# Norm scalings moved from VectorE to ScalarE, the tail written into the engines' orders, the last gates by halves

## Chip, cores and metric
One core of one Trainium2 chip (trn2). The metric is the device time of one launch in microseconds; the kernel before is given by the median of three runs, and one execution was taken by the profiler.

## The reference, cut to what matters
Four sequences (B = 4) of 512 positions, 128 features, 16 heads of 8. A block of two halves with adaptive layer norms. The second half is not an ordinary FFN: it is an LSTM-like scan over the four sequences, so batch b's gates need the state that batch b-1 left, and the outputs of all four need the last state.

```python
h = _layernorm(x) * (1 + ca) + sa
x = x + ga * attention(h, WQ, WK, WV, WO)      # causal, fp32, row maximum subtracted
h = _layernorm(x) * (1 + cb) + sb
def step(c, xt):                               # xt: batch t of h, c: [512, 128]
    ft = sigmoid(xt @ wf.T + c @ uf.T + bf)
    it = sigmoid(xt @ wi.T + c @ ui.T + bi)
    gt = tanh(xt @ wc.T + c @ uc.T + bc)
    return ft * c + it * gt, None
c_final, _ = lax.scan(step, c0, h)
x = x + gb * tanh(einsum('tbi,oi->tbo', h, wo) + c_final @ uo.T + bo)
```

## The kernel before
The work of attention is cut into 16 groups (4 batches by 4 groups of 4 heads). A group has ten banks of scores, each bank 512 columns wide and made of one or two causal strips, and goes through them twice. The first pass finds the row maxima: TensorE writes a bank (`max`, L812; L794 for group 0), VectorE takes the maximum of each strip (L592) into `negm`; three banks (`ps_max`) go round. The maxima are split into bf16 parts (`max_parts`, L372 to L375, on GpSimd), transposed (`maxT`, L884), copied by ScalarE and stored by DMA as rows of the stacked Q, so that the second pass subtracts them within the product. The second pass: TensorE writes a bank (`exp`, L827, two banks `ps_exp`), ScalarE makes the exponential (L412), GpSimd zeroes the blocks above the diagonal (`mask`, L383), and TensorE multiplies with V in four banks of fp32 products (`pv`, L846) into `ps_out`. ScalarE copies `ps_out` (`out_copy`, L423), TensorE transposes it (`outT`), VectorE divides by the sums (`norm`), then come `attnT` (L894), `wo` (L900) and VectorE's residual addition (L670).

Each of the eight layer norms has statistics on VectorE (L634, L637), `rstd` on GpSimd (L334, L341), a scaling of four 128x128 tiles on VectorE (`apply1`, `apply2`, L646; the last norm L712), four transposes (L756) and a ScalarE pass with scale and shift (L473, L505). The projections of q, k and v stand in L875 and L880; q and k are split into three bf16 parts (ScalarE, then VectorE's L654, then ScalarE and GpSimd) and stacked by DMA. Gates (`gate_f`, `gate_i`, `gate_c`) are one product with the state (L906) and one with the input (L910) into a shared bank, a tanh on ScalarE (L399), and `forget` (L561) and `state` (L566, L569) on VectorE.

What sets the order around the change: each engine executes in order, and four written lists (`PE_ORDER`, `ACT_ORDER`, `DVE_ORDER`, `POOL_ORDER`) say in which order each one runs the tokens; `exp*2` is two banks. Semaphores link the lists. The shared banks (`ps_shared`, two) are taken in turns in the order of the tokens of `SHARED` in `PE_ORDER`. `NORMS` is the order of the statistics, `SCALED_BY_ACT` the norms whose scaling stands in `ACT_ORDER`; for these GpSimd also makes `shift` (L336, L338). In the kernel before, `ACT_ORDER` has none. `REPEATS` says which maxima banks TensorE computes once or twice more with the same result; `FILL` and `WARM` are more such fillers.

Before the last maximum (bank 159), `PE_ORDER` of the kernel before has 144 exp banks, 53 pv and three gates; after it come 16 exp banks, gates of batch 1 and 2 and the rest of pv. VectorE's list has two `stat2`, two `apply2` and three `wo` before it. Behind the written orders, code outside of them runs batch 3's tail: the last attention output by halves (`HALVES`, 256 columns each; L520, L933, L689, L940, L525, L946, L699, L703, L390, L712, L955, L528), the gates with the state (L921), the gates with the input (L960), the output with the input (L927), a tanh for each gate (the third by halves), the last state by halves, and eight pieces (half by batch): the output with the state (L977), a tanh (L538), the scaling by the gate (L727), two transposes (L982), the addition (L733) and the DMA out (L307). In that tail ScalarE copies `ps_out` only after all tokens of `ACT_ORDER`, `gate_i` of batch 2 among them.

SP's queue loads the inputs; x of batch 1 is its sixth DMA (L279). ScalarE's queue has the second half of batch 0's x (L402) and `c` (L403).

## Time and profile before

| | us |
|---|---|
| median of 3 runs | 201.52 (200.41 to 202.09) |
| profiled execution, its own time | 199.95 |
| its span | 198.2 |
| TensorE, VectorE, ScalarE, GpSimd busy | 182.0, 165.8, 130.5, 83.4 |
| granted TensorE clock, mean | 1.00 |

The span runs from the first to the last instruction that the profile shows; some 1.75 us of the execution's own time lie outside of it. Each engine's busy time is the union of its instructions. A product's record holds its drain, so TensorE reads busier than it is. "PE ps_max L812" names an engine, the tile it writes and the line. In the rows, PE is TensorE, PEld its weight loads, DVE VectorE, ACT ScalarE, POOL GpSimd; a q behind the name is the queue of that engine. A group's row has the count, then busy us and mean ns of one, then the idle time before them with what ended it.

### The profile page before, as it was taken

The numbers are of one execution on the slowest core, as the hardware profiler recorded it, in microseconds if no ns is written. First come the engines' busy times: TensorE is split into PE (matmuls) and PEld (weight loads), VectorE is DVE, ScalarE is ACT, GpSimd is POOL, SyncE is SP. The second block draws the span as 40 slices with busy tenths as digits, with TensorE's granted clock in tenths as the row PEclk, the third lists the DMA queues.
The fourth block names the chain that finished last, engine by engine and source line by source line (L and its number), as shares of the span: only waits on it lengthen the run. The fifth ranks groups of instructions, "written<-read, shape, count | busy, mean of one in ns | idle before, by whom it ended". The sixth has DMA issues, their size and how long they took to land.

```text
span 198.2 us, 4503 instructions
## 1 busy us (share of the span) xinstructions
PE 182.0 (92%) x1457; PEld 86.9 (44%) x1458; DVE 165.8 (84%) x682; ACT 130.5 (66%) x260; POOL 83.4 (42%) x201
## 2 busy tenths in 40 slices
PE   6899979988999999989999999999999899968993
PEld 6745345424333442324344344344343334346871
DVE  2689999999999999999999999999899163146374
ACT  4454166858787768588769779888879577230551
POOL 5640106586153845167336346264562645004000
PEclk9999999999999999999999999999999999999999
DMA  5814273222000222200023220000000000000016
GB/s 156 215 44 156 96 225 85 92 83 87 6 0 12 70 82 96 85 2 0 6 81 107 85 69 3 2 2 6 2 2 3 4 0 3 0 0 2 0 29 186
DMA packets 14176, 10.83 MB, mean 55 GB/s; under 512 B 3068, under 2 KB 13820, under 8 KB 14076
## 3 DMA queue, kind: packets, MB, share of 16 engines
q1 hardware_dynamic: 12552, 9.94, 16.5%
q10 hardware_dynamic: 1600, 0.59, 1.2%
q8 instruction: 12, 0.20, 0.4%
q14 instruction: 12, 0.10, 0.2%
HBM read 2.36 MB, written 1.05 MB: 17 GB/s over the span
## 4 chain that ended last, share of the span: by engine, by line
PE 50%; DVE 32%; ACT 6%; issue 5%; POOL 2%; DMA 1%; ACTq 1%; POOLq 0%; DVEq 0%
DVE ps_max L592 19%; PE ps_out L846 10%; PE ps_max L812 9%; PE ps_exp L827 8%; ACT Pr L412 4%; DVE negm L592 4%; PE ps_shared L910 3%; PE ps_shared L906 3%; PE ps_max L794 3%; DVE z_sb L646 2%; PE ps_shared L875 2%; PE ps_shared L880 2%; DMA x_sb<-in_x 1%; PE ps_max L960 1%; PE ps_shared L756 1%
## 5 line engine op out<-in xcount | busy, mean ns | idle before, releaser
L592 DVE CUSTOM_DVE_ANT_0 ps_max<-ps_max,mask 128x512 f32<-128x512 f32 (+3 forms) x256 | 116.3, 523 | 1.9 <-PE ps_max L812 1.7
L412 ACT ACTIVATE Pr<-ps_exp 128x512 f32<-128x512 f32 x160 | 88.3, 599 | 26.8 <-PE ps_exp L827 25.8
L383 POOL TENSOR_SCALAR_AFFINE_SELECT Pr<-Pr 128x256 f32<-128x256 f32 (+1 forms) x96 | 44.6, 495 | 42.9 <-ACT Pr L412 40.0
L812 PE MATMUL ps_max<-Kst,Qst 64*128 64x384 bf16 (+3 forms) x300 | 53.3, 300 | 3.3 <-DVE negm L592 2.8
L827 PE MATMUL ps_exp<-Qst,Kst 64*128 64x128 bf16 (+3 forms) x256 | 49.9, 300 | 2.6 <-ACT Pr L412 2.1
L846 PE MATMUL ps_out<-Pr,Vst 128*18 128x128 f32 (+3 forms) x512 | 43.8, 437 | 0.3 <-issue 0.3
L592 DVE DVE_READ_ACCUMULATOR2_ANT negm<- 128x1 f32 x256 | 35.4, 138 | 0.0
L827 PEld LDWEIGHTS ps_exp<-Qst,Kst 64*128 64x128 bf16 x256 | 15.9, 94 | 34.1 <-ACT Pr L412 23.6
L812 PEld LDWEIGHTS ps_max<-Kst,Qst 64*128 64x128 bf16 x300 | 19.2, 94 | 24.2 <-DVE negm L592 15.9
L372 POOL CAST mparts<-negm 128x16 bf16<-128x16 f32 x16 | 3.5, 218 | 33.5 <-DVE negm L592 33.5
L846 PEld LDWEIGHTS ps_out<-Pr,Vst 128*18 128x18 f32 x512 | 10.2, 96 | 16.2 <-issue 14.3
L561 DVE SCALAR_TENSOR_TENSOR fc<-gates,state 128x512 f32<-128x512 f32 x4 | 3.0, 748 | 11.0 <-ACT gates L399 11.0
L478 ACT ACTIVATE parts_sb<-ps_shared 128x512 bf16<-128x512 f32 x8 | 4.8, 599 | 11.1 <-PE ps_shared L875 10.2
L646 DVE TENSOR_SCALAR z_sb<-x_sb,meanvar,rstd 128x128 f32<-128x128 f32 x28 | 9.3, 394 | 2.8 <-POOL rstd L341 2.8
L910 PE MATMUL ps_shared<-h2T,ffn_wT 128*128 128x512 f32 x18 | 9.4, 602 | 0.2 <-ACT h2T L505 0.2
L634 DVE BATCH_NORM_STATS2 stats<-x_sb 128x6 f32<-128x128 f32 x28 | 6.1, 276 | 3.7 <-DMA x_sb<-in_x 3.7
L875 PE MATMUL ps_shared<-hT,w_qkv 128*128 128x512 f32 x16 | 8.8, 632 | 0.2 <-DVE rem L654 0.2
L794 PE MATMUL ps_max<-k_first,q_first 32*128 32x512 f32 (+3 forms) x32 | 8.0, 464 | 0.1
L341 POOL TENSOR_TENSOR rstd<-rstd,m_half 128x4 f32<-128x4 f32 x7 | 7.3, 1047 | 0.6
L359 POOL TENSOR_TENSOR parts_sb<-rem,parts_sb 128x512 bf16<-128x512 f32 x6 | 6.9, 1155 | 0.2 <-ACT parts_sb L428 0.2
L762 PE MATMUL ps_out<-ident 128*128 128x128 f32 x28 | 5.3, 358 | 1.6 <-POOL ident L323 1.6
L906 PE MATMUL ps_shared<-state,ffn_wT 128*128 128x512 f32 x12 | 6.5, 627 | 0.0
(148 smaller groups left out, 213.4 us busy)
## 6 DMA issues: line engine op xcount, KB each, us to landing
Qst<-parts_sb SPq DMA_DIRECT2D x47, 64.0 KB, 2.3
Kst<-parts_sb SPq DMA_DIRECT2D x45, 64.0 KB, 2.1
out<-Pr SPq DMA_DIRECT2D x8, 128.0 KB, 2.0
x_sb<-in_x SPq DMA_DIRECT2D x3, 256.0 KB, 4.4
ffn_wT<-in_ffn SPq DMA_DIRECT2D x1, 512.0 KB, 3.9
wmod_sb<-in_wmod SPq DMA_DIRECT2D x1, 256.0 KB, 4.2
Qst<-Qst SPq DMA_DIRECT2D x2, 128.0 KB, 2.5
Kst<-Kst SPq DMA_DIRECT2D x2, 128.0 KB, 2.6
```

What stands on the lines that cost most here:

```text
L341: nc.gpsimd.tensor_tensor(out=rstd[:, m % 2, 1], in0=rstd[:, m % 2, 0], in1=m_half[:], op=ALU.pow).then_inc(ln_rstd, 1)
L383: last = nc.gpsimd.affine_select(out=blocks, in_=blocks, compare_op=ALU.is_ge, fill=0.0, base=0, pattern=[[0, blocks.shape[1]], [1, P]], c ...
L412: nc.scalar.activation(Pr[:, g % 2, k], ps_exp[n % 2][:], ACT.Exp, scale=SCALE).then_inc(exp_drained, 1)
L592: last = nc.vector.tensor_tensor_reduce(out=pb[:, c0:c0 + w], in0=pb[:, c0:c0 + w], in1=mask[:, S - w:S], scale=-1.0, scalar=-MASKED, op0= ...
L646: nc.vector.tensor_scalar(z_sb[:, m % 2, i], src[:, n, i], meanvar[:, m % 2, i, 0:1], rstd[:, m % 2, 1, i:i + 1], ALU.subtract, ALU.mult). ...
L794: last = nc.tensor.matmul(pb[:, c0:c0 + w], q_first[rows, P * i:P * (i + 1)], k_first[rows, 0:w], start=True, stop=True)
L812: last = nc.tensor.matmul(pb[:, c0:c0 + w], Qst[head_rows(h), b % 2, (h0 + h) // 2, P * i:P * (i + 1)], Kst[head_rows(h), b % 2, (h0 + h) ...
L827: last = nc.tensor.matmul(ps_exp[n % 2][:, c0:c0 + w], Kst[head_rows(h), b % 2, (h0 + h) // 2, P * j:P * (j + 1)], Qst[head_rows(h), b % 2 ...
L846: last = nc.tensor.matmul(ps_out[CW * x:CW * x + 2 * VW, P * j:S], v, Pr[:, g % 2, bk, c0:c0 + S - P * j], start=gg == 0 and j == 0, stop= ...
L875: fills(nc.tensor.matmul(pb[:], w_qkv[:, "qk".index(kind)], hT[:, n % 2], start=True, stop=True))
L906: nc.tensor.matmul(pb[:], ffn_wT[:, 4 + i], state2[:], start=True, stop=False)
L910: fills(nc.tensor.matmul(pb[:], ffn_wT[:, i], h2T[:, n], start=n == 0, stop=True))
```

## The change
1. Six of the eight norm scalings (`apply1` of batches 1 to 3, `apply2` of batches 0 to 2) stand in ScalarE's order instead of VectorE's. Batch 0's first and batch 3's last stay on VectorE. GpSimd makes `shift` for the six.
2. x of batch 1 is loaded by ScalarE's queue (third) instead of SP's. Its statistics stand before batch 0's scaling on VectorE.
3. All four orders are rewritten, and with them REPEATS (30 repeated banks instead of 39). Before the last maximum there are now 140 exp banks, 52 pv and two gates; VectorE has two `wo` before it. q's first product comes before k's.
4. The split of the last group's maxima is on VectorE.
5. Batch 2's gates (`late_f`, `late_i`, `late_c`) are made in the maxima banks, which are free by then; one stands before the last four pv, two behind.
6. The tail of batch 3 stands in the orders as `last_...` tokens. ScalarE copies the last attention output right behind the last pv. Batch 3's gates take the state whole (`gate_s`) and the input by halves (`gate_h`), each half with its own tanh, forget and state.
7. The output's product with the input is 512 wide for batches 0 to 2 (`out_h`). The pieces are transposed into halves of the three maxima banks (`turned`), three pieces behind (`LAG`) instead of two.

```diff
-REPEATS = {10: 2, 11: 2, 12: 1, 13: 1, 21: 1, 22: 2, 23: 2, 24: 2, 25: 2, 26: 2, 27: 2, 28: 2, 29: 1, 30: 1, 31: 1, 32: 1,
-           38: 1, 39: 1, 40: 1, 41: 1, 42: 1, 60: 2, 61: 2, 62: 2, 63: 2, 81: 1}
+REPEATS = {10: 2, 11: 2, 12: 1, 13: 1, 17: 1, 18: 2, 19: 2, 20: 2, 21: 2, 22: 1, 23: 1, 25: 1, 26: 1, 27: 1, 28: 1, 29: 1, 30: 1, 31: 1, 56: 1, 57: 1, 58: 1, 71: 1, 80: 1, 81: 1}
...
 PE_ORDER = order("""
...
-attnT gate_i exp max exp max wo exp*2 pv max exp*2 lnT2 pv exp*2 pv*2 maxT exp*2 gate_f gate_c exp*2 gate_i exp*2 pv exp*2
-lnT2 pv exp*2 outT pv*2 exp*2 gate_c gate_f pv*4 gate_i
...
+pv*3 exp max*2 exp lnT2 exp max*2 exp attnT gate_i exp*2 wo maxT exp pv exp*2 pv*3 exp*2 gate_f exp*2 gate_c exp*2 gate_i
+exp*2 pv exp*2 lnT2 pv exp*2 pv*2 exp*2 late_i outT pv*4 late_f last_outT late_c last_outT last_attnT out_h last_attnT
+last_wo out_h last_wo gate_s*2 out_h last_lnT gate_s gate_h last_lnT gate_h*2 out_h gate_h*2 out_h gate_h
 """)
 ACT_ORDER = order("""
...
+silu ones_k lnT1 apply1 q q0 mid_q k mid_k load lnT1 k maxT mid_k diag q v exp*4 mid_q bias exp maxT exp*11 maxT exp v exp*3
+apply1 exp*3 lnT1 exp*3 maxT exp*2 k exp*2 out_copy exp*2 q exp mid_k exp*2 maxT exp mid_q exp*6 apply1 outT exp*4 maxT exp
...
+exp*2 attnT exp*2 apply2 exp*6 maxT exp*2 outT exp out_copy exp lnT2 exp*2 outT apply2 exp gate_c exp*2 maxT exp*2 gate_f
+exp*2 lnT2 exp*2 attnT gate_i exp*5 maxT exp*2 out_copy exp gate_f exp apply2 exp*2 gate_c exp*2 gate_i exp*2 lnT2 exp*4
+last_out late_i last_out outT late_f late_c last_attnT*2 last_lnT last_gate last_lnT last_gate*5
 """, {"apply1": 1})
 DVE_ORDER = order("""
-stat1 silu apply1 mod stat1 mod2 q k0 apply1 lo_q k max*2 lo_k max*11 q max*3 k max*17 stat1 max*9 apply1 max*10 q max*5 k
-max*5 stat1 max ga max apply1 max*9 k max*13 q max*21 norm max*25 wo max norm max*9 stat2 max*2 wo max*2 apply2 max*6 norm
-max*2 stat2 max*3 apply2 max wo max*2 forget state forget stat2 apply2 state norm forget state
-""")
+stat1 silu stat1 apply1 mod mod2 q k0 lo_q k max*2 lo_k max*10 k max*5 q max*16 stat1 max*11 stat1 max*4 k max*3 q max*11 ga
+max*14 k max*17 q max*12 norm max*23 norm max*3 wo max*3 stat2 max*6 wo max*5 stat2 max*9 norm max*6 max_parts forget state
+wo stat2 forget state norm last_norm forget last_norm state last_x*2 last_z*2 last_forget last_state last_forget last_state
+""", {"max_parts": G - 1})
 POOL_ORDER = order("""
...
+rstd1*2 consts v_clear max_parts lo_k max_parts lo_q mask*2 max_parts mask halve_u rstd1 mask max_parts mask*2 max_parts mask
...
-        ps_piece = [*ps_exp, ps_out, *ps_half, *ps_max]
+        ps_h = [[*ps_exp, ps_out, ps_half[c]] for c in range(2)]
...
+        def turned(k):
+
+            return ps_max[k % 3][:, HALVES[k // 3 % 2][0]]
...
-            sp.dma_start(x_sb[:, 1], x[1].rearrange("(i p) d -> p i d", p=P)).then_inc(x_in[1], 16)
...
+            act.dma_start(x_sb[:, 1], x[1].rearrange("(i p) d -> p i d", p=P)).then_inc(x_in[1], 16)
...
+                if kind in LATE:
+                    i = LATE.index(kind)
+                    act.wait_ge(late_filled[i], 1)
+                    act.wait_ge(state_ready, B - 1)
+                    tanh_gate(gates[:, i], ps_gate[i][:], i).then_inc(late_drained[i], 1)
...
+                if kind == "last_gate":
+                    half, i = divmod(n, 3)
+                    act.wait_ge(state_ready, B)
+                    act.wait_ge(gate_filled, n + 1)
+                    cols = HALVES[half][0]
+                    tanh_gate(gates[:, i, cols], ps_gate[i][:, cols], i).then_inc(gate_ready, 1)
...
-            act.wait_ge(state_ready, B)
-            for i in range(3):
-                act.wait_ge(gate_filled, i + 1)
-                for cols in [slice(0, S)] if i < 2 else [cols for cols, _ in HALVES]:
-                    tanh_gate(gates[:, i, cols], ps_gate[i][:, cols], i).then_inc(gate_ready, 1)
...
+                elif kind == "max_parts":
+
+                    dve.wait_ge(max_drained, NBANK * (n + 1))
+                    wait_filled(dve, "maxT", n - 2)
+                    dve.wait_ge(max_split, n)
...
+                if kind in LATE:
+                    i = LATE.index(kind)
+                    pe.wait_ge(max_drained, NBANK * G)
+                    pe.wait_ge(state_ready, B - 1)
+                    nc.tensor.matmul(ps_gate[i][:], ffn_wT[:, 4 + i], state2[:], start=True, stop=False)
+                    wait_drained(pe, "lnT2", B - 2)
+                    nc.tensor.matmul(ps_gate[i][:], ffn_wT[:, i], h2T[:, B - 2], start=False, stop=True).then_inc(late_filled[i], 1)
+                    continue
...
+                if kind == "gate_h":
+                    c, i = divmod(n, 3)
+                    cols = HALVES[c][0]
+                    pe.wait_ge(last_h2T, c + 1)
+                    if c:
+                        pe.wait_ge(gate_ready, i + 1)
+                    nc.tensor.matmul(ps_gate[i][:, cols], ffn_wT[:, i], h2T[:, B - 1, cols], start=False, stop=True,
+                                     skip_group_check=True).then_inc(gate_filled, 1)
+                    continue
...
-            for k in range(len(pieces) + 2):
+            for k in range(len(pieces) + LAG):
                 if k < len(pieces):
                     c, t = pieces[k]
                     cols = HALVES[c][0]
                     if t == 0:
                         pe.wait_ge(state_ready, B + c + 1)
+                    if c:
+                        pe.wait_ge(h_ready, t + 1)
+                    nc.tensor.matmul(ps_h[c][t][:, cols], ffn_wT[:, 7], state2[:, cols], start=False, stop=True,
+                                     skip_group_check=True).then_inc(h_filled, 1)
```

## Rows read from the trace of the kernel before
**Rows 1.** The page: busy time and share of each engine.
```profile
PE 182.0 (92%) x1457; PEld 86.9 (44%) x1458; DVE 165.8 (84%) x682; ACT 130.5 (66%) x260; POOL 83.4 (42%) x201
```
**Rows 2.** Groups of VectorE from 14.3 to 152.5 us.
```profile
L592 DVE CUSTOM_DVE_ANT_0 ps_max<-ps_max,mask 128x512 f32<-128x512 f32 (+3 forms) x256 | 116.3, 523 | 1.9 <-PE ps_max L812 1.7
...
L646 DVE TENSOR_SCALAR z_sb<-x_sb,meanvar,rstd 128x128 f32<-128x128 f32 x16 | 5.9, 433 | 0.0
...
L670 DVE TENSOR_TENSOR x_sb<-ps_shared,x_sb 128x512 f32<-128x512 f32 x3 | 2.1, 684 | 0.0
```
**Rows 3.** Stretches: length, busy PE, PEld, DVE, ACT, POOL, granted clock, DMA share, GB/s.
```profile
14.30:152.50 138.20, 131.27 (x1167) 56.33 (x1167) 136.07 (x579) 103.13 (x210) 63.96 (x160) 1.00 0.18 56
...
120.00:150.60 30.60, 30.19 (x284) 13.06 (x286) 29.94 (x128) 26.04 (x53) 15.50 (x40) 1.00 0.01 3
150.60:166.20 15.60, 14.66 (x110) 5.66 (x109) 8.54 (x28) 11.66 (x23) 8.15 (x15) 1.00 0.01 1
166.20:189.80 23.60, 20.92 (x112) 13.64 (x110) 9.56 (x33) 7.91 (x17) 3.34 (x7) 1.00 0.00 1
```
**Rows 4.** Groups of ScalarE by form, whole span.
```profile
L412 ACT ACTIVATE Pr<-ps_exp 128x512 f32<-128x512 f32 x160 | 88.3, 599 | 26.8 <-PE ps_exp L827 25.8 <-PE ps_out L846 0.3
...
L473 ACT ACTIVATE hT<-ps_shared,mod 128x512 f32<-128x512 f32 x4 | 3.1, 773 | 1.7 <-PE ps_shared L756 1.7
...
L528 ACT ACTIVATE h2T<-ps_shared,mod 128x256 f32<-128x256 f32 x2 | 1.1, 564 | 5.1 <-PE ps_shared L955 5.1
```
**Rows 5.** The start in order of time: start us, us, engine, line.
```profile
1.34 0.48 ACTq L403 DMA_DIRECT2D c_cols<-in_c  x1
...
3.21 0.44 SPq L279 DMA_DIRECT2D x_sb<-in_x  x1
...
6.36 1.12 DVE L646 TENSOR_SCALAR z_sb<-x_sb,meanvar,rstd 128x128 f32<-128x128 f32 x4 [1.32 <-POOL rstd L341]
...
7.78 0.87 DVE L634 BATCH_NORM_STATS2 stats<-x_sb 128x6 f32<-128x128 f32 x4 [0.17 <-DMA x_sb<-in_x]
...
12.06 1.11 DVE L646 TENSOR_SCALAR z_sb<-x_sb,meanvar,rstd 128x128 f32<-128x128 f32 x4
...
14.30 0.69 DVE L592 CUSTOM_DVE_ANT_0 ps_max<-ps_max,mask 128x512 f32<-128x512 f32 x1
```
**Rows 6.** Groups of TensorE from 150.6 to 166.2 us.
```profile
L846 PE MATMUL ps_out<-Pr,Vst 128*18 128x384 f32 (+3 forms) x56 | 4.4, 414 | 0.0
...
L827 PE MATMUL ps_exp<-Qst,Kst 64*128 64x256 bf16 (+3 forms) x26 | 3.6, 300 | 0.0
...
L884 PE MATMUL ps_shared<-ident_b,mparts 128*128 128x128 bf16 x1 | 0.2, 217 | 0.9 <-POOL mparts L375 0.9
```
**Rows 7.** Groups of TensorE by form, whole span.
```profile
L910 PE MATMUL ps_shared<-h2T,ffn_wT 128*128 128x512 f32 x18 | 9.4, 602 | 0.2 <-ACT h2T L505 0.2
...
L900 PE MATMUL ps_shared<-wo_gated,attnT 128*128 128x128 f32 x24 | 3.4, 286 | 0.0
...
L894 PE MATMUL ps_shared<-ident,attn 128*128 128x128 f32 x12 | 2.0, 286 | 0.0
```
**Rows 8.** The tail in order of time, from the last maxima on.
```profile
167.41 1.35 POOL L383 TENSOR_SCALAR_AFFINE_SELECT Pr<-Pr 128x512 f32<-128x512 f32 x3 [2.03 <-ACT Pr L412]
...
169.79 2.35 PE L846 MATMUL ps_out<-Pr,Vst 128*18 128x512 f32 x32
...
172.06 1.12 PE L906 MATMUL ps_shared<-state,ffn_wT 128*128 128x512 f32 x2
...
175.19 0.68 PE L933 MATMUL ps_shared<-ident,oT 128*128 128x128 f32 x4 [1.14 <-ACT oT L520]
...
189.76 1.22 DVE L727 TENSOR_SCALAR Pr<-Pr,gate_cols 128x256 f32<-128x256 f32 x3 [0.56 <-ACT Pr L538]
```
**Rows 9.** Who waited for whom, 60 to 90 us: total, times, longest.
```profile
PEld ps_exp L827 <- ACT Pr L412: 5.3, 8, 1.1
...
PEld ps_max L812 <- DVE negm L592: 4.8, 10, 0.9
```

More of the change, by code:

```diff
@@ L537, in _ @@
                     act.wait_ge(h_filled, B * half + t + 1)
-                    nc.scalar.activation(h_out[:, t, cols], ps_piece[B * half + t][:, cols], ACT.Tanh, bias=bias_cols[:, 3:4]).then_inc(h_ready, 1)
+                    nc.scalar.activation(h_out[:, t, cols], ps_h[half][t][:, cols], ACT.Tanh, bias=bias_cols[:, 3:4]).then_inc(h_ready, 1)
         @block.vector
@@ new lines, in _ @@
+                if kind == "last_attnT":
+                    pe.wait_ge(attn_ready, B)
+                    pe.wait_ge(last_attn, n + 1)
+                    for i in HALVES[n][1]:
+                        last = nc.tensor.transpose(ps_half[n][:, P * i:P * (i + 1)], attn[:, i], ident[:])
+                    last.then_inc(last_attnT, 1)
+                    continue
+                if kind == "last_wo":
+                    pe.wait_ge(last_attnT_copied, n + 1)
+                    for i in HALVES[n][1]:
+                        last = nc.tensor.matmul(ps_half[n][:, P * i:P * (i + 1)], attnT[:, P * i:P * (i + 1)], wo_gated[:, B - 1], start=True, stop=True)
+                    last.then_inc(last_wo, 1)
+                    continue
@@ new lines, in _ @@
+                if kind == "last_lnT":
+                    m = len(NORMS) - 1
+                    for i in HALVES[n][1]:
+                        pe.wait_ge(ln_z[m % 2], NT * (m // 2) + i + 1)
+                        last = nc.tensor.transpose(ps_half[n][:, P * i:P * (i + 1)], z_sb[:, m % 2, i], ident[:])
+                    last.then_inc(last_lnT, 1)
+                    continue
+                if kind == "gate_s":
+                    pe.wait_ge(late_drained[n], 1)
+                    pe.wait_ge(state_ready, B)
+                    nc.tensor.matmul(ps_gate[n][:], ffn_wT[:, 4 + n], state2[:], start=True, stop=False, skip_group_check=True)
+                    continue
@@ L885, in _ @@
                                               mparts[:, n % 2], ident_b[:]))
+                elif kind == "last_outT":
+                    pe.wait_ge(out_drained, G // 2 + n)
+                    for i in HALVES[n][1]:
+                        last = nc.tensor.transpose(pb[:, P * i:P * (i + 1)], oT[:, 1, P * i:P * (i + 1)], ident[:])
+                    last.then_inc(last_outT, 1)
                 elif kind == "outT":
@@ L924, in output_with_input @@
-            def output_with_input(k):
-                c, t = pieces[k]
-                cols = HALVES[c][0]
-                nc.tensor.matmul(ps_piece[k][:, cols], ffn_wT[:, 3], h2T[:, t, cols], start=True, stop=False)
-            for c, (_, tiles) in enumerate(HALVES):
-                take_shared(f"last_half{c}", n)
-                pe.wait_ge(out_drained, G // 2 + c)
-                for i in tiles:
-                    last = nc.tensor.transpose(ps_half[c][:, P * i:P * (i + 1)], oT[:, 1, P * i:P * (i + 1)], ident[:])
-                last.then_inc(last_outT, 1)
@@ L965, in _ @@
-            output_with_input(B - 1)
-            output_with_input(B)
-            for i in range(3):
-                pe.wait_ge(gate_ready, (1, 2, 4)[i])
-                output_with_input(B + 1 + i)
-            for k in range(len(pieces) + 2):
+            for k in range(len(pieces) + LAG):
                 if k < len(pieces):
```

267 lines of the change are left out of this document (132 added, 135 removed).

## The prediction

> **What bounds the kernel now.** I read the page first, then the stretches, then the groups of the engine that is full. The page gives TensorE 92%, VectorE 84%, ScalarE 66% of the span [rows 1], and that alone misleads. By stretch, VectorE is busy 136.07 of the 138.2 us from 14.3 to 152.5 [rows 3]: this is the stretch of the maxima, 256 strips, 16 groups of heads. VectorE idles 1.9 us in it for a product [rows 2]. TensorE's 131.27 us there [rows 3] count each product's drain and the repeated products; its weight loads still wait for the other two engines, 10.1 us in the 30 us from 60 to 90 alone [rows 9]. So the last maximum comes when VectorE has done its list, and each us taken off that list is worth up to a us.
>
> From 150.6 us (the last product for the maxima) to 166.2 (the last for the exps) the bound is another: TensorE is busy 14.66 of 15.6 us, VectorE 8.54, ScalarE 11.66 [rows 3]. The only idle time of TensorE there is 0.9 us before the transpose of the last maxima, waiting for GpSimd's split [rows 6]. From 166.2 to 189.8 one dependent chain runs over all engines, TensorE busy 20.92 of 23.6 [rows 3]; the last 8.4 us are eight pieces of output and their DMA. The end is thus three stretches in a row: VectorE's list, TensorE's list, the chain.
>
> **The change, part by part.**
>
> *A, VectorE's list up to the last maximum.* Five scalings that stood in front of it leave VectorE. One is batch 1's first norm, at 12.06 [rows 5], counted under the start. The other four are the 16 instructions inside the stretch: 5.9 us [rows 2]. The residual addition of batch 2 (`wo`) moves behind the last maximum: 2.1 / 3 = 0.7 us [rows 2]. Sum -6.6 us. Statistics, remainders and two of the three residual additions stay. Nothing else hides these: idle time in the stretch is 2 us of 138.
>
> *The start.* Batch 1's x goes from the sixth place on SP's queue to the third on ScalarE's: issued at about 1.8 (behind the one of 1.34, 0.48 long) instead of 3.21 [rows 5]. VectorE stopped waiting for it at 7.78, so it took up to 4.6 us to land, and would now land by 6.4. But its statistics now stand in front of batch 0's scaling, which started at 6.36 [rows 5]; they take 1.3 us (0.87 and the aggregation), so that scaling may start at 7.7: up to +1.3, nothing if x lands by 5.1. ScalarE's scaling of batch 1 stands before its copies of q, which holds these by under 1 us. Against that, VectorE loses 1.11 us of scaling before its first maximum at 14.30 [rows 5]. GpSimd makes batch 1's rstd before the mask; the mask is then some 2 us later, and the first product for the maxima, which waits for it, comes later than that still. ScalarE's third DMA issue (0.45 us) lies ahead of its table load, in time in which it waits for c. I take 0; bounds -1.1 and +1.5.
>
> *B, the load on ScalarE.* The trace has no 128-wide pass with both scale and bias from memory. 512 wide it takes 773 ns, 256 wide 564 [rows 4], so 0.82 ns a column and 459 ns at 128. Exps in a row overlap by 0.05 (599 against 88.3 / 160 = 0.55) [rows 4]: four passes are 4 x 0.46 - 3 x 0.05 = 1.7 us, the six scalings 10.2 us, more than the 5.9 / 4 = 1.5 us that VectorE gives up for each. Before 100 us ScalarE has room. In 120 to 150.6 it is busy 26.04 of 30.6 [rows 3]. Two scalings come into that stretch (+3.4), four exps go behind it (-2.2, the order has 140 instead of 144 before the last maximum), and a copy and a tanh (-1.3): 25.9 us, in a stretch to be 27.3 long: 95% instead of 85%. While ScalarE scales, TensorE waits with the next exps, and products for the maxima stand behind them in its queue; three banks of maxima (0.65 us a strip of 512 and less) cover about 2 us. If all is hidden the cost is 0; if ScalarE keeps no more than its 85%, the stretch is 25.9 / 0.85 = 30.4 long and costs 3.1. The order moves the exps back, which speaks for the lower end: I take +1.0.
>
> The Trainium skill says in "ScalarE: Activation LUTs", *What ACT_TABLE_LOAD costs*, that an activation with one pointer operand takes about 280 ns + 0.833 ns a column, that each further pointer adds about 93 ns, and that neighbours overlap by about 93. By that page (an estimate) a scaling is 480 ns and four are 1.64 us, so it speaks against the change as the rows do: the work costs more where it goes. No row here has this very pass.
>
> *C, from the last maximum to the last exp.* TensorE's list there grows. By the two orders it gains attention's transpose of batch 2 (2.0 / 3 = 0.66), a gate product (9.4 / 9 = 1.04, its group has two records a product), batch 2's `wo` (3.4 / 3 = 1.13) [rows 7], four exp banks (3.6 / 14 = 0.26 each, 1.03) and one pv bank (4.4 / 7 = 0.63) [rows 6]; it loses two sets of four transposes (0.66 each), one of them moved behind the last exp. Sum +3.1, to 17.8 busy. The split of the last maxima goes to VectorE, which is free there, and with `wo` and others in front of its transpose TensorE has work meanwhile: -0.9 [rows 6]. ScalarE's 11.66 [rows 3] become 11.66 + 2.2 + 0.6 + 0.6 + 1.7 - 1.2 = 15.6. Two engines at 15.6 and 17.8 that hand banks to each other lose something: +0.9. Together +3.1; bounds +1.5 (the busy times overlap, so their sum is too high) and +4.5.
>
> *D, from the last exp to the last pv.* The mask over the last exps ends at 168.76; the pv that wait for it start at 169.79, because two gates of batch 2 stand in front [rows 8]. After, one gate and the transposes stand there, 1.7 us behind the last exp against 2.6 for exp and mask: -1.0.
>
> *E, the chain behind the last pv.* Before, from 172.06 to the first scaled output at 189.76: 17.7 us [rows 8]. It had TensorE idle 1.1 us before 175.19, since ScalarE's queue had a gate's tanh before the copies of the attention output [rows 8]; after, these copies come first. The last step's gates by halves let the first half's state end before the second half's gates are made. Against this the two late gates (3.4 us of TensorE) stand between the transposes, the output's products between the short ones, and ScalarE has six half tanh instead of two whole and two half (+0.8, mostly beside other work). Following the written order product by product, about 0.86 us for 512 columns of fp32 (my estimate: the 1.04 of [rows 7] less the drain that a next product hides) and half of it for 256, TensorE is through its list 15.6 us after the last pv, ScalarE's tanh of the last gate ends at 16.3 and VectorE's last state at 17.2, where the scaled outputs begin: -0.5. D and E together can't win more than the idle time of the stretch, 2.7 us [rows 3]; at worst E is +1. The last eight pieces keep their pace: VectorE's two passes a piece set it, and the lag of 3 changes none.
>
> *Fillers.* REPEATS has 9 fewer repeated banks. The granted clock is 1.00 in all stretches shown [rows 3]; I count no change.
>
> Sum: -6.6 + 0 + 1.0 + 3.1 - 1.0 - 0.5 = -4.0 us. The profiled execution took 199.95 us (span 198.2), so the same execution would be 195.9. The median of the three runs is 201.52, 0.8% above it; taken from there the forecast is 197.5 us.
>
> **Rivals.** *1, ScalarE takes over as the bound* from about 110 us on: B at 3.1, C at 4.5, for -6.6 + 3.1 + 4.5 - 1.5 = -0.5, so 201.0. For it: 95% load asked of an engine that waits for each bank. Against: it waits 25.8 us for products in the whole run [rows 4], and part of that goes when products come sooner. *2, everything comes through*: B at 0, C at 1.5, D and E at the 2.0, the start at -0.3: -7.4, so 194.1. For it: the busy times of C overlap. Against: two engines near full. *3, TensorE's clock falls*, slower than before. The fillers at maxima banks 38 to 42 and 60 to 63 go (13 repeats of a bank), those at 17 to 31 and 56 to 58 don't stand in the same places. The granted clock is full now [rows 3]; if it fell to its lower level, 1.2 GHz, work would double there. From 60 to 90 TensorE waits 10.1 of 30 us [rows 9], so 20 us of work would be 40: +10 for 30 us, a third of a us for each. Up to 12 us at that level are paid by the 4 us gained; from there on it decides. With 20 us it is +6.7 - 4.0 = +2.7, so 204.2. Against: fillers go where TensorE has become busier with the faster VectorE.
>
> The Trainium skill's page "TensorE: Matmul & The Clock Gate", Part 1, says that the throttled state is the default and activity releases it; by that rule dropping fillers is what could bring rival 3 about.
>
> **How the numbers follow.** The forecast gets 0.55, with a range of its own from 195.3 to 199.7; rival 1 0.18, rival 2 0.18, rival 3 0.09. The range that leaves out 2 in 10: from rival 2's 194.1 to near rival 1's 201.0, thus 194.0 to 200.9. A measurement can tell about 1%, 2 us. Faster by over 1% (under 199.5): 0.54 of the forecast's own, rival 2, and a little of rival 1: 0.76. Within 1%: 0.16. Slower: rival 3 with its milder forms less: 0.08.
>
> **What would show it.** In the profile after, scalings on ScalarE at about 0.46 us each and none on VectorE between 14 and 145 us; the last maximum near 146.5 (152.5 before); VectorE's idle time for products up from 1.9 to about 3; the last exp's product near 163.7; the last pv done about 4.9 later; the first scaled output 17.2 behind that. Wrong would be: VectorE idle over 5 us before the last maximum (rival 1), a granted clock under 1.00 in any stretch (rival 3), a first maximum later than 15.5, or more than 19 us between last maximum and last exp.

## The result, and the profile after

The kernel after takes 199.07 us (median of 16 runs, 197.58 to 200.28) beside 201.68 us for the kernel before on the same chip (200.02 to 203.94): ratio 0.990, 95% interval 0.988 to 0.993. The forecast was 4.0 us less, 2.0%; it became 1.0%, 2.0 us by the ratio. The profiled execution took 200.25 us (span 198.5) at a mean clock of 0.974; most others had about 0.98. Executions of one kernel differ in their mean granted clock (the kernel before: 200.2 us at 1.00 or 201.8 at 0.991; f4 below: 196.0 at 1.00 to 204.9 at 0.948); below, a median is of all executions and a ratio leaves the slowest ones out, and where it matters executions at a like clock are compared.

First the page of after: busy time and share of each engine, then the granted clock in 40 slices of 5 us, then VectorE's maxima and the load of batch 1's x.

```profile
PE 185.4 (93%) x1429; PEld 86.3 (43%) x1430; DVE 160.7 (81%) x663; ACT 139.4 (70%) x286; POOL 84.1 (42%) x209
...
PEclk9756999999999999999999999999999999999999
...
L607 DVE CUSTOM_DVE_ANT_0 ps_max<-ps_max,mask 128x512 f32<-128x512 f32 (+3 forms) x256 | 116.2, 527 | 1.4 <-PE ps_max L848 1.2
...
L462 ACT ACTIVATE z_sb<-x_sb,shift,rstd 128x128 f32<-128x128 f32 x24 | 9.9, 498 | 0.3 <-POOL shift L345 0.3
...
x_sb<-in_x ACTq DMA_DIRECT2D x1, 256.0 KB, 6.3
```

Against [rows 1] VectorE is 5.1 us shorter and ScalarE 8.9 longer: the scalings have moved. TensorE has 28 records fewer and is 3.4 us busier. The second line says where to look: three slices, from 5 to 20 us, have a clock under full; the same line of before has nines throughout. Then the milestones, by which a change in many places is split. All are from one profiled execution each; the last column is the variant that the experiments end with (g1_start_whole).

| stretch, us | forecast of the change | before | after | g1 |
|---|---|---|---|---|
| start to the first maximum | 0 | 14.3 | 20.6 | 14.5 |
| first to last maximum | -6.6 + 1.0 = -5.6 | 137.9 | 132.5 | 132.5 |
| to the last exp's product | +3.1 | 14.1 | 16.5 | 16.5 |
| to the last pv | -1.0 | 5.9 | 4.6 | 4.6 |
| to the first scaled output | -0.5 | 17.6 | 15.9 | 15.9 |
| to the end of the span | 0 | 8.4 | 8.4 | 8.4 |
| sum | -4.0 | 198.2 | 198.5 | 192.4 |

All that lies behind the first maximum brought -6.0, more than forecast. The start cost +6.3. (The sum, +0.3, isn't the -2.0 of the times: the profiled execution of after is 1.2 us above its median, that of before 1.7 below its own.) So this is the start of after in order of time (start us, us, engine, line; in brackets the idle time before it and what ended it):

```profile
1.85 0.46 ACTq L411 DMA_DIRECT2D x_sb<-in_x  x1
...
8.16 0.87 DVE L649 BATCH_NORM_STATS2 stats<-x_sb 128x6 f32<-128x128 f32 x4 [2.54 <-DMA x_sb<-in_x]
...
9.36 1.08 DVE L661 TENSOR_SCALAR z_sb<-x_sb,meanvar,rstd 128x128 f32<-128x128 f32 x4
...
9.82 1.15 PE L792 MATMUL ps_shared<-ident,z_sb 128*128 128x128 f32 x4 [3.05 <-DVE z_sb L661]
...
11.69 1.64 ACT L462 ACTIVATE z_sb<-x_sb,shift,rstd 128x128 f32<-128x128 f32 x4
...
13.47 1.92 PE L969 MATMUL ps_shared<-hT,w_qkv 128*128 128x512 f32 x2
...
15.17 3.34 PE L812 MATMUL ps_exp<-hT,w_first 128*128 128x512 f32 x4
...
18.35 1.02 PE L969 MATMUL ps_shared<-hT,w_qkv 128*128 128x512 f32 x2
...
20.64 0.69 DVE L607 CUSTOM_DVE_ANT_0 ps_max<-ps_max,mask 128x512 f32<-128x512 f32 x1
```

VectorE waits 2.54 us before the statistics of batch 1, because x lands 6.3 us after its issue and not within 4.6. Batch 0's scaling, which waits for nothing else, is queued behind: 9.36 instead of 6.36 [rows 5], 3.0 later. TensorE has only that to wait for and idles 3.05 us. Then everything it does takes longer: a pair of 512-column products 1.92 us at 13.47, a like pair 1.02 at 18.35. From the scaling to the first maximum it is 11.28 us; by [rows 5] it was 14.30 - 6.36 = 7.94. That is the other 3.3 us; 2.4 of them are in two rows, L969 and L812, 5.3 us together for work that takes 1.0 and 1.9 at full clock. In the kernel before, TensorE idles 0.52 us at the same place, and the work of L812 (L776 there) takes 1.88:

```profile
6.86 1.01 PE L756 MATMUL ps_shared<-ident,z_sb 128*128 128x128 f32 x4 [0.52 <-DVE z_sb L646]
...
10.03 1.88 PE L776 MATMUL ps_exp<-hT,w_first 128*128 128x512 f32 x4
```

The stretches of after (length, busy PE, PEld, DVE, ACT, POOL, granted clock, DMA share, GB/s) agree:

```profile
5.00:10.00 5.00, 1.54 (x12) 1.08 (x11) 2.17 (x13) 1.90 (x2) 1.66 (x4) 0.79 0.75 219
9.80:20.00 10.20, 10.16 (x35) 6.09 (x35) 4.50 (x15) 4.62 (x9) 4.40 (x9) 0.59 0.12 34
20.00:30.00 10.00, 9.88 (x71) 5.19 (x65) 9.87 (x38) 1.69 (x4) 0.83 (x4) 1.00 0.35 114
```

TensorE was busy 1.54 of the 5 us from 5 to 10; from 9.8 to 20 us the clock is 0.59, thus most of the time at the lower level of 1.2 GHz, with TensorE busy almost without a gap; the pair at 18.35 is at full speed again.

The Trainium skill says in "TensorE: Matmul & The Clock Gate", Part 1, that the throttled state is the default and activity releases it. These rows agree: an idle stretch, then half speed, then activity, then full speed. They don't show that the idle stretch is needed for the fall; e3 and f1 below have the lower clock behind 0.66 and 0.64 us of idle time.

The rest of after, first by stretch, in the same columns (the second starts in the exps behind the last maximum, the third is the chain):

```profile
120.00:150.60 30.60, 30.09 (x285) 12.78 (x283) 29.85 (x127) 26.53 (x57) 16.20 (x41) 1.00 0.03 7
...
151.20:169.50 18.30, 18.23 (x130) 7.06 (x128) 8.91 (x31) 16.29 (x33) 7.69 (x16) 1.00 0.01 2
169.50:190.10 20.60, 20.60 (x105) 12.17 (x104) 9.76 (x33) 8.72 (x21) 3.26 (x7) 1.00 0.00 1
```

ScalarE is busy 26.53 us in the 30.6 before 150.6 (26.04 before [rows 3]; its exps alone still wait 4.2 us there, almost all for products), and VectorE 29.85. In the 27.3 us that correspond to the forecast's stretch (124.2 to 151.5 in after) ScalarE is busy 24.69, 90%. Between the last maxima and the last exp TensorE has 18.23 of 18.3 us to do, ScalarE 16.29: TensorE's list is the bound. In the chain TensorE's idle 2.7 us [rows 3] are gone. And the last maxima and the tail of after in order of time:

```profile
152.97 0.13 DVE L607 DVE_READ_ACCUMULATOR2_ANT negm<- 128x1 f32 x1
...
153.14 0.20 DVE L708 CAST mparts<-negm 128x16 bf16<-128x16 f32 x1
...
153.94 0.17 DVE L711 TENSOR_TENSOR mparts<-mrest,mparts 128x16 bf16<-128x16 f32 x1
...
154.31 0.22 PE L978 MATMUL ps_shared<-ident_b,mparts 128*128 128x128 bf16 x1
```

```profile
171.85 2.35 PE L882 MATMUL ps_out<-Pr,Vst 128*18 128x512 f32 x32
...
174.26 0.38 ACT L473 ACTIVATE oT<-ps_out 128x256 f32<-128x256 f32 x1 [4.04 <-PE ps_out L882]
...
175.95 0.38 PE L983 MATMUL ps_shared<-ident,oT 128*128 128x128 f32 x2
...
190.12 1.22 DVE L763 TENSOR_SCALAR Pr<-Pr,gate_cols 128x256 f32<-128x256 f32 x4
```

The split of the last maxima is over 1.0 us after them, and its transpose waits for nothing (0.9 idle in [rows 6]). The copy of the attention output stands right behind the last pv, and L983, the transposes that idled 1.1 us in [rows 8] (L933 there), idles no more.

### The profile page after: what moved, and what is told of

It is laid out like the page before. It is cut to its first block, busy times and chain, and to the rows that moved or that the text cites. A ratio compares the mean times of both kernels' runs of the same rounds, so it can differ in the third digit from the quotient of the medians.

```text
span 198.5 us, 4487 instructions
## 1 busy us (share of the span) xinstructions
PE 185.4 (93%) x1429; PEld 86.3 (43%) x1430; DVE 160.7 (81%) x663; ACT 139.4 (70%) x286; POOL 84.1 (42%) x209
## 4 chain that ended last, share of the span: by engine, by line
PE 66%; ACT 18%; issue 4%; DMA 3%; DVE 3%; POOL 2%; ACTq 2%; DVEq 0%; POOLq 0%
PE ps_out L882 15%; PE ps_exp L863 11%; ACT Pr L420 11%; PE ps_max L848 10%; PE ps_shared L969 4%; DMA x_sb<-in_x 3%; PE ps_max L830 3%; ACT z_sb L462 3%; PE ps_shared L1009 2%; PE ps_shared L792 2%; PE ps_shared L988 2%; PE ps_shared L974 2%; PE ps_exp L812 2%; ACTq L526 2%; PE ps_max L894 1%
## 5 line engine op out<-in xcount | busy, mean ns | idle before, releaser
L863 PE MATMUL ps_exp<-Qst,Kst 64*128 64x384 bf16 (+3 forms) x256 | 50.7, 300 | 2.8 <-ACT Pr L420 1.4
L848 PE MATMUL ps_max<-Kst,Qst 64*128 64x384 bf16 (+3 forms) x284 | 51.6, 301 | 0.4 <-DVE negm L607 0.2
L607 DVE DVE_READ_ACCUMULATOR2_ANT negm<- 128x1 f32 x256 | 36.5, 143 | 0.0
L863 PEld LDWEIGHTS ps_exp<-Qst,Kst 64*128 64x128 bf16 x256 | 16.1, 94 | 34.4 <-ACT Pr L420 25.9
L848 PEld LDWEIGHTS ps_max<-Kst,Qst 64*128 64x128 bf16 x284 | 18.1, 94 | 24.6 <-DVE negm L607 11.4
L462 ACT ACTIVATE z_sb<-x_sb,shift,rstd 128x128 f32<-128x128 f32 x24 | 9.9, 498 | 0.3 <-POOL shift L345 0.3
L969 PE MATMUL ps_shared<-hT,w_qkv 128*128 128x512 f32 x16 | 9.6, 684 | 0.2 <-DVE rem L669 0.2
L591 DVE RECIPROCAL recip<-unscaled 128x64 f32<-128x64 f32 (+1 forms) x4 | 2.0, 501 | 7.6 <-ACT unscaled L531 7.6
L792 PE MATMUL ps_shared<-ident,z_sb 128*128 128x128 f32 x28 | 5.2, 311 | 3.1 <-DVE z_sb L661 3.1
L507 ACT ACTIVATE hT<-ps_shared,mod 128x512 f32<-128x512 f32 x4 | 3.1, 776 | 7.0 <-PE ps_shared L792 4.1
L581 DVE SCALAR_TENSOR_TENSOR ig<-gates 128x512 f32<-128x512 f32 (+1 forms) x5 | 2.9, 584 | 5.8 <-ACT gates L406 5.8
L669 DVE TENSOR_TENSOR rem<-ps_shared,parts_sb 128x512 f32<-128x512 f32 x8 | 5.5, 690 | 2.3 <-ACT parts_sb L512 2.3
```

What stands on the lines that cost most here:

```text
L462: nc.scalar.activation(z_sb[:, m % 2, i], (x_sb if kind == "apply1" else x2_sb)[:, n, i], ACT.Identity, scale=rstd[:, m % 2, 1, i:i + 1], ...
L607: last = nc.vector.tensor_tensor_reduce(out=pb[:, c0:c0 + w], in0=pb[:, c0:c0 + w], in1=mask[:, S - w:S], scale=-1.0, scalar=-MASKED, op0= ...
L792: last = nc.tensor.transpose(pb[:, P * i:P * (i + 1)], z_sb[:, m % 2, i], ident[:])
L848: last = nc.tensor.matmul(pb[:, c0:c0 + w], Qst[head_rows(h), b % 2, (h0 + h) // 2, P * i:P * (i + 1)], Kst[head_rows(h), b % 2, (h0 + h) ...
L863: last = nc.tensor.matmul(ps_exp[n % 2][:, c0:c0 + w], Kst[head_rows(h), b % 2, (h0 + h) // 2, P * j:P * (j + 1)], Qst[head_rows(h), b % 2 ...
L969: fills(nc.tensor.matmul(pb[:], w_qkv[:, "qk".index(kind)], hT[:, n % 2], start=True, stop=True))
```

## The experiments

Ratios are to the kernel before, run beside each variant. Milestones come from one profiled execution of a variant.

### The start: the order, the queue or the clock

**e1_stat_after**: batch 1's statistics back behind batch 0's scaling.

```diff
-stat1 silu stat1 apply1 mod mod2 q k0 lo_q k max*2 ...
+stat1 silu apply1 mod stat1 mod2 q k0 lo_q k max*2 ...
```

> The changed kernel with one token moved: batch 1's statistics stand behind batch 0's scaling on VectorE again; its x still comes by ScalarE's queue. Theory (the order on VectorE: batch 0's scaling waits behind statistics whose x lands late, TensorE then idles 3 us and its clock falls): batch 0's scaling starts near 6.5 us instead of 9.36, the granted clock is full at the start, the first maximum is near 14.5 to 15.5 instead of 20.6, and the time is 5 us under the changed kernel's, about 194, ratio to before 0.965. Rival (the queue: x on ScalarE's queue holds up the other loads, wmod and w_first among them, and this delays the start by itself): the first maximum stays later than 17.5 and the time over 196.

195.63 us, ratio 0.973 [0.966, 0.981]. Three of the four executions lie at 195.4 to 195.65: one token moved two places gives 1.7% (3.4 us). The fourth, which is the profiled one, took 200.5 us: its clock is 1.00 until 15 us, 0.61 from 15 to 20 and about 0.5 from 20 to 30. The rows below, up to the first maximum, are at full speed. Batch 0's scaling starts at 6.57.

```profile
9.38 1.02 PE L969 MATMUL ps_shared<-hT,w_qkv 128*128 128x512 f32 x2
...
11.05 1.65 ACT L462 ACTIVATE z_sb<-x_sb,shift,rstd 128x128 f32<-128x128 f32 x4 [2.16 <-POOL shift L345]
...
12.60 0.57 ACT L512 ACTIVATE parts_sb<-ps_shared 128x512 bf16<-128x512 f32 x1
...
14.64 0.66 PE L830 MATMUL ps_max<-k_first,q_first 32*128 32x512 f32 x1 [1.66 <-DVE k_first L616]
...
15.88 0.70 DVE L607 CUSTOM_DVE_ANT_0 ps_max<-ps_max,mask 128x512 f32<-128x512 f32 x1
```

The first maximum comes at 15.88, 4.8 us sooner than in after, 1.6 later than before, and 0.4 behind the latest that was expected. The rows show why: ScalarE waits 2.16 us for GpSimd's `shift` and scales batch 1 before it copies q at 12.60, which it did at 10.23 before; VectorE's copy of k is behind that, and TensorE idles 1.66 us.

**e2_load_sp**: x of batch 1 back in the sixth place of SP's queue, the statistics left first.

```diff
+            sp.dma_start(x_sb[:, 1], x[1].rearrange("(i p) d -> p i d", p=P)).then_inc(x_in[1], 16)
             sp.dma_start(wo_sb[:], WO[:, :]).then_inc(wo_in, 16)
...
-            act.dma_start(x_sb[:, 1], x[1].rearrange("(i p) d -> p i d", p=P)).then_inc(x_in[1], 16)
```

> The changed kernel with x of batch 1 back in the sixth place of SP's queue; the statistics still stand before batch 0's scaling. Theory of the order on VectorE: x lands near 7.7 (as in the kernel before), so batch 0's scaling starts near 9.0 instead of 9.36; the time is within 1.5 us of the changed kernel's 199.1. Rival of the queue: the loss goes, 194 to 195.

199.2 us, ratio 0.991 [0.987, 0.995]: the same as after. Scaling at 8.86, first maximum at 20.29. The queue is not the cause of the loss: x lands at 7.65 there and at about 8.1 on ScalarE's queue, though issued 1.4 us earlier.

```profile
8.86 1.08 DVE L661 TENSOR_SCALAR z_sb<-x_sb,meanvar,rstd 128x128 f32<-128x128 f32 x4
...
12.96 1.91 PE L969 MATMUL ps_shared<-hT,w_qkv 128*128 128x512 f32 x2
...
14.67 3.49 PE L812 MATMUL ps_exp<-hT,w_first 128*128 128x512 f32 x4
```

**e3_fillers**: the wait left as it is, but TensorE kept at work by 24 more filler transposes ahead of batch 0's.

```diff
-WARM = {"first": 19, "lnT1": 4, "hT": 5}
+WARM = {"first": 19, "lnT1": 28, "hT": 5}
```

> The changed kernel with 28 instead of 4 filler transposes ahead of batch 0's transposes, which fill TensorE's idle 3 us without ending the wait. If the loss at the start is the wait (3 us) and, as much again, TensorE's clock at its lower level behind it: the granted clock is 1.00 from 9 us on, batch 0's scaling still starts near 9.4, the first maximum near 17.5 instead of 20.6, the time near 196, ratio 0.975. If the wait alone makes the loss: within 1 us of 199.1, and the first maximum stays near 20.

197.76 us, ratio 0.985 [0.978, 0.993], between the two expectations. The fillers left 0.66 us idle, but the clock still fell (0.66 in the stretch from 10 to 15 us), only later: the pair at 12.06 takes 1.91, the four products behind it 2.49 instead of 3.34, and the first maximum comes at 18.39.

```profile
9.52 1.01 PE L792 MATMUL ps_shared<-ident,z_sb 128*128 128x128 f32 x4 [0.66 <-DVE z_sb L661]
...
12.06 1.91 PE L969 MATMUL ps_shared<-hT,w_qkv 128*128 128x512 f32 x2
...
13.77 2.49 PE L812 MATMUL ps_exp<-hT,w_first 128*128 128x512 f32 x4
```

It shows that part of the loss is the clock's and not the wait's (2.25 us of the first maximum, with the scaling only 0.3 earlier), not the whole split. The three other executions (197.2 to 197.8, at a recorded clock of 0.992 to 0.999) are still 3.1 to 3.7 us above g1 below, near the 3.0 of the wait. And it shows that filling the idle stretch did not hold the clock in the profiled one.

**e4_stat_and_load**: e1 and e2 together.

> Both undone: the statistics behind batch 0's scaling, and x by SP's queue in its sixth place. Theory of the order on VectorE: within 1 us of the run with the statistics alone moved back, about 194. Rival of the queue: 194 here and over 196 there. If both are over 196, the late start has another cause (q's product first, ScalarE's scaling of batch 1 before its copies of q, the rstd before the mask).

195.6 us, ratio 0.973 [0.966, 0.981], as e1, again with one execution in four at 200.4 and a lower clock behind 15 us: once the statistics stand behind the scaling, the queue of the load is of no account.

**g4_before_start_changed**: the other way round, the kernel before with nothing but the new start.

```diff
-stat1 silu apply1 mod stat1 mod2 q k0 ...
+stat1 silu stat1 apply1 mod mod2 q k0 ...
...
-            sp.dma_start(x_sb[:, 1], x[1].rearrange("(i p) d -> p i d", p=P)).then_inc(x_in[1], 16)
...
             act.dma_start(c_cols[:], c).then_inc(c_in, 16)
+            act.dma_start(x_sb[:, 1], x[1].rearrange("(i p) d -> p i d", p=P)).then_inc(x_in[1], 16)
```

> The kernel before with the start of the change alone: x of batch 1 third on ScalarE's queue, its statistics before batch 0's scaling on VectorE. Theory: batch 0's scaling starts near 9.3 instead of 6.36, TensorE idles 3 us, its clock falls, and the first maximum comes near 19.5 to 20.5 instead of 14.3: +4.5 to +6 us, 205 to 206. Rival (something else of the changed orders is needed for the loss): under +3.5, the wait alone.

206.53 us, ratio 1.026 [1.020, 1.032]: 5.2 us slower. The same pattern at the same place:

```profile
7.91 0.87 DVE L634 BATCH_NORM_STATS2 stats<-x_sb 128x6 f32<-128x128 f32 x4 [2.73 <-DMA x_sb<-in_x]
...
9.57 1.05 PE L756 MATMUL ps_shared<-ident,z_sb 128*128 128x128 f32 x4 [2.25 <-DVE z_sb L646]
...
14.93 3.04 PE L776 MATMUL ps_exp<-hT,w_first 128*128 128x512 f32 x4
...
20.36 0.69 DVE L592 CUSTOM_DVE_ANT_0 ps_max<-ps_max,mask 128x512 f32<-128x512 f32 x1
```

So the price of this step, alone in a kernel that is otherwise that of before, is more than the whole gain that was forecast.

### The whole start put back

**f1_start_as_before**: e1, and batch 1's scaling back on VectorE, with GpSimd's order to match.

```diff
-stat1 silu stat1 apply1 mod mod2 q k0 lo_q k ...
+stat1 silu apply1 mod stat1 mod2 q k0 apply1 lo_q k ...
...
-silu ones_k lnT1 apply1 q q0 mid_q ...
+silu ones_k lnT1 q q0 mid_q ...
...
-rstd1*2 consts v_clear max_parts ...
+rstd1 consts rstd1 v_clear max_parts ...
```

> The start as in the kernel before, the rest changed: batch 1's statistics behind batch 0's scaling, batch 1's scaling on VectorE (five of eight scalings stay on ScalarE), its rstd behind the mask; x of batch 1 still by ScalarE's queue. Theory (with the statistics moved back, q's copy on ScalarE still waits for batch 1's scaling, 12.60 instead of 10.23 us, and delays the first maximum by 1.6 us): the first maximum is near 14.4 to 14.8, the time 1.2 us under that of the run with the statistics alone moved back (195.6), near 194.3; the granted clock is 1.00 in 10 to 30 us. Rival (q's product before k's is what delays the first maximum): it stays near 15.9 and the time near 195.6.

196.35 us, ratio 0.969 [0.961, 0.977], from 194.53, 194.67, 198.02 and 201.68. The two short ones had a clock of about 0.995, the others 0.973 and 0.956; the profile is of the longest and shows 0.50 from 10 to 15 and from 25 to 30 us. Near full clock this is 1.0 us below e1, which is what the scaling on ScalarE's path to q cost there; why the clock falls in some executions was not found. The profile has rows that bear on the start:

```profile
7.16 1.00 PE L792 MATMUL ps_shared<-ident,z_sb 128*128 128x128 f32 x4 [0.64 <-DVE z_sb L661]
...
10.39 1.91 PE L969 MATMUL ps_shared<-hT,w_qkv 128*128 128x512 f32 x2
```

Nothing waits for x here, TensorE idles 0.64 us, and yet the pair is at half speed and the first maximum comes at 18.44. f3 below, with the same start and the same 0.64 us, has the pair at 1.02 us in its profile. So the wait is not the only way to the slow start. Among the profiled executions, that pair is slow in all four kernels with the statistics first (after, e2, e3, g4) and in one of the ten others (f1).

**g1_start_whole**: f1, x on SP's queue (the edit of e2), and the product for k's first strips (`k0`) before that for q's (`q0`), as before.

```diff
-mod lnT1 mod2 q q0 k0 k max*2 ...
+mod lnT1 mod2 q k0 q0 k max*2 ...
```

> The whole start as in the kernel before (statistics of batch 1 behind batch 0's scaling, its scaling on VectorE, its rstd behind the mask, x of batch 1 by SP's queue, k's product before q's), the rest as changed. Theory: ScalarE's third DMA issue delays its table load and silu, and TensorE's first products, by 0.3 to 0.5 us, and q's product first delays k's copy; with both undone the first maximum is at 14.3 and the time 193.8 to 194.3 in runs at full clock, ratio 0.968 to before like for like, and runs in which the clock falls at the start are fewer. Rival: these make no difference, 194.6 as in the run with the start as before, and as many runs with a lower clock.

194.15 us (194.02 to 195.62 in 6 runs), ratio 0.966 [0.962, 0.971], with a clock of 0.996 to 0.999 in five of them. This version beats both kernels: 3.4% below before (3.0% against the executions of before at full clock, 200.2) and, by the two ratios, 2.4% or 4.8 us below after.

```profile
6.57 1.12 DVE L661 TENSOR_SCALAR z_sb<-x_sb,meanvar,rstd 128x128 f32<-128x128 f32 x4 [1.32 <-POOL rstd L349]
...
7.84 0.88 DVE L649 BATCH_NORM_STATS2 stats<-x_sb 128x6 f32<-128x128 f32 x4
...
14.51 0.69 DVE L607 CUSTOM_DVE_ANT_0 ps_max<-ps_max,mask 128x512 f32<-128x512 f32 x1
```

The statistics now start at 7.84 with nothing to wait for; the first maximum is at 14.51. From there on the table's stretches are those of after to a tenth, so the two differ in the start alone.

### Fillers

**f4_fillers_before** is f1 with before's REPEATS (39 repeated banks for 30), **g2_all_fillers** is g1 with both lists united (the edit has 52 repeated banks, not the 49 of the expectation).

```diff
-REPEATS = {10: 2, 11: 2, 12: 1, 13: 1, 17: 1, 18: 2, 19: 2, 20: 2, 21: 2, 22: 1, 23: 1, 25: 1, ...
+REPEATS = {10: 2, 11: 2, 12: 1, 13: 1, 21: 1, 22: 2, 23: 2, 24: 2, 25: 2, 26: 2, 27: 2, 28: 2, ...
```

> The start as before, with REPEATS of the kernel before (39 repeated banks instead of 30, at other places). If the fillers only hold the clock and it holds either way: within 0.7 us of the run with the start as before. If they cost TensorE time where it is full (banks 22 to 42, 60 to 63): +1 to +2. If the changed table lets the clock fall somewhere in 30 to 100 us in some runs: this one is faster.

> The same with both tables of fillers together (49 repeated banks). If the lower clock in some runs comes from TensorE's light load in the first maxima banks that the table of the changed kernel leaves without fillers: the granted clock is over 0.99 in all runs, and the time 194 to 195.5. If the fall starts before the maxima (idle TensorE in the first 15 us): the same spread of clocks as without them, and the fillers cost up to 1 us.

f4: 200.16 us, ratio 0.986 [0.981, 0.992], ten runs from 195.99 (clock 1.00) to 204.9 (0.948): its fastest is 1.4 us above those of f1, and the clock fell in most runs all the same. g2: 196.2 us, ratio 0.978 [0.971, 0.984], 1.5 us above g1 in its shorter runs, and one of its four is at 0.983, against the expectation of over 0.99 in all. Neither list of more fillers gained anything; in both runs they cost time.

### The other terms

**f2_all_vector**: f1 with the five other moved scalings back in VectorE's list as well.

```diff
-max*16 stat1 max*11 stat1 max*4 k max*3 q max*11 ga
+max*16 stat1 max*5 apply1 max*6 stat1 max*4 k max*3 q max*9 apply1 max*2 ga
...
-wo max*3 stat2 max*6 wo max*5 stat2 max*9 norm
+wo max*3 stat2 max*6 wo max*4 apply2 max stat2 max*8 apply2 max norm
```

> The same with all eight scalings on VectorE again, in places of the order like those of the kernel before (50th maximum and so on). It measures steps A and B. If the four scalings in VectorE's list are worth what they take there: +5.9 us on the last maximum, and some of it won back behind it where ScalarE has four scalings less: 199 to 200, 4.5 to 6 us over the run with the start as before. If ScalarE's load ate a part of the gain: under +3.

201.26 us, ratio 0.993 [0.988, 0.998], by the ratios 4.8 us above f1. Both have unequal clocks; at 0.996 it is 198.25 against 194.6, 3.7 us. Four of the five scalings lie before the last maximum, and for them steps A and B make 5.9 - 1.0 = 4.9 us. So the run lands at or under what was forecast: taking the work off VectorE pays. Of the 5.9 us that it takes off, 1.1 to 2.2 are lost again elsewhere, where B had 1.0; no run measures B alone.

**f3_tail_order**: f1 with batch 3's attention output copied behind the late gates again.

```diff
-... late_i outT pv*4 late_f last_outT late_c last_outT last_attnT
+... late_i outT pv*4 late_f late_c last_outT*2 last_attnT
...
-last_out late_i last_out outT late_f late_c last_attnT*2 ...
+late_i outT late_f late_c last_out*2 last_attnT*2 ...
```

> The start as before, and one piece of the tail undone: ScalarE copies the last attention output only after the three late gates' tanh, and TensorE makes all late gates ahead of the last transposes. It measures a part of step E. Prediction by the chain (the copies wait 1.5 to 3 us more): +1.5 to +3.0 us. Rival (TensorE's list sets the end of the chain, so the order within it costs nothing): under +0.7.

199.71 us, ratio 0.982 [0.973, 0.990]; its two runs at 0.999 took 197.04 and 197.08, 2.5 us above f1's two short ones.

```profile
172.02 2.35 PE L882 MATMUL ps_out<-Pr,Vst 128*18 128x512 f32 x32
...
178.62 0.65 ACT L473 ACTIVATE oT<-ps_out 128x256 f32<-128x256 f32 x2
...
179.14 0.68 PE L983 MATMUL ps_shared<-ident,oT 128*128 128x128 f32 x4 [1.14 <-ACT oT L473]
```

The copies start 6.6 us after the last pv's start (2.4 in after), TensorE idles 1.14 us again, and the chain is longer.

**g3_split_pool**: g1 with the last group's split on GpSimd again.

```diff
-... max*6 max_parts forget state
+... max*6 forget state
...
-max_parts mask rstd2 mask max_parts mask*3 rstd2 mask*3
+max_parts mask rstd2 mask max_parts mask*2 max_parts mask rstd2 mask*3
```

> The start whole, and the split of the last group's maxima back on GpSimd. It measures the -0.9 of step C. Prediction: +0.4 to +1.0 us over the run with the start whole; if TensorE has other work meanwhile (attention's transpose, a gate, wo stand in front): under +0.3.

195.93 us, ratio 0.977 [0.970, 0.983]: 1.8 to 2.1 us above g1, about twice the upper end of what was expected.

```profile
145.91 1.80 POOL L398 TENSOR_SCALAR_AFFINE_SELECT Pr<-Pr 128x512 f32<-128x512 f32 x3 [2.96 <-ACT Pr L420]
...
146.56 0.13 DVE L607 DVE_READ_ACCUMULATOR2_ANT negm<- 128x1 f32 x1
...
147.66 0.65 POOL L380 CAST mparts<-negm 128x16 bf16<-128x16 f32 x1
148.40 0.66 POOL L381 TENSOR_TENSOR mrest<-negm,mparts 128x16 f32<-128x16 f32 x1
...
149.40 0.22 POOL L383 TENSOR_TENSOR mparts<-mrest,mparts 128x16 bf16<-128x16 f32 x1
...
149.76 0.22 PE L978 MATMUL ps_shared<-ident_b,mparts 128*128 128x128 bf16 x1 [1.69 <-POOL mparts L383]
```

The last maximum is there at 146.69. GpSimd first ends three masks, a us later, then needs 1.96 us for what VectorE does in 1.0: the split is over 2.9 us after the maximum instead of 1.0, and the stretch to the last exp is 18.3 instead of 16.5 us. The loss goes through almost whole.

## Why the prediction was right or wrong

The failed step is **The start**, put at 0 with bounds of -1.1 and +1.5. It measured +6.3 in the profile and 4.8 (after against g1) to 5.2 us (g4) in the times. The order of two steps on VectorE carries most of it: 4.8 us of the first maximum and 3.4 us of the time (e1). Three things in the step were wrong.

- *When x lands.* The prediction took the 4.6 us that the load had needed at most from the sixth place and moved it to an earlier issue. It landed 6.3 us after its issue, no earlier than from SP's queue (e2). A load's time had been read as a property of the load, and [rows 5] gave no ground for moving it. In the first 8 us it is one of several that share the DMA engines, which are busy 0.75 of the time from 5 to 10 us; that this sharing is what made it slow is likely, and no run isolates it.
- *What stands behind the wait.* It was seen that the statistics now stood in front of batch 0's scaling, and written that this is "nothing if x lands by 5.1". The bound of +1.3, the statistics' own time, holds for an x that lands by 6.4. Every us beyond that comes on top: it landed at about 8.1, 1.7 later, and 1.3 + 1.7 are the 3.0 us by which the scaling came later. e1 and g4 show that this order is the cause.
- *What idles meanwhile.* TensorE had only that scaling to wait for. Its clock went to the lower level, and the products behind it took nearly twice as long: 3.3 us more. That is rival 3's mechanism, at a place where the prediction did not look: it asked what fewer fillers do in the maxima, and there the runs with more fillers gained nothing (f4, g2). The text had priced it, "20 us of work would be 40", and never applied it to an idle stretch that the change itself could make. That the clock was low is shown; that the idle stretch alone lowered it is not, since it also fell in e3, where fillers ran, and in f1, which has no such wait.

The rest, step by step:

- *A and B*: -5.6 forecast, -5.4 measured; f2 gives 3.7 to 4.8 us for what they had at 4.9. Four passes take 1.64 us (the row at 11.69); the figure of 1.7 from the neighbouring widths was close. The estimate in the prediction by the Trainium skill's "ScalarE: Activation LUTs", *What ACT_TABLE_LOAD costs*, from its time of one pass, the price of a second pointer and the overlap of neighbours, was 1.64 as well, and the trace agrees. ScalarE's load in the 27.3 us was 24.7 us, 90% (25.9 and 95% forecast); it did not become the bound (rival 1). VectorE's idle time for products went down, not up (1.4 from 1.9, 3 forecast).
- *C*: +3.1 forecast, +2.4 measured. The sum was near. The split's share in it was too small: 0.9, the idle time that it showed, while undoing it costs 1.8 to 2.1 (g3), since GpSimd's masks and slower operations come on top. The other terms of C, +4.0 together, then come to about +4.3.
- *D*: -1.0 forecast, -1.3 measured.
- *E*: -0.5 forecast, -1.7 measured. The mis-sized term is the early copies: they were credited with the 1.1 us of idle time that they end, and are worth 2.5 (f3), since in the new order the late gates would stand ahead of them.
- *Fillers*: no loss is seen, as forecast; f4 and g2 found nothing to regain.
- *Rivals*: none came as written. Behind the first maximum all went nearly as in rival 2 (-6.0 of its -7.1 without the start), and the start took it away again. The two marks "a first maximum later than 15.5" and "a granted clock under 1.00 in any stretch" named the place.

Small remainders: in e1 1.0 to 1.4 us of the start come from ScalarE's scaling standing before its copy of q; the prediction had "under 1 us". In after that scaling ends at 13.3, ahead of the copy of q, which waits for TensorE's product until 15.42, so it costs nothing there. Why e1, e4, f1, f2, f3 and f4 have executions with a lower clock between 8 and 35 us, or at 70 us, and g1 nearly none is open. How the 6.3 us of the start divide into wait and clock is read from the rows (3.0 and 3.3); e3 confirms that both are there, not the shares.
